# One-block Perceiver kernel: mean from four padded columns of the output product, norms by ScalarE's logarithm and exponential

### Which function is being tuned?

```python
def _layernorm(x, axis=-1, eps=1e-05):
    m = jnp.mean(x, axis=axis, keepdims=True)
    v = jnp.var(x, axis=axis, keepdims=True)
    return (x - m) / jnp.sqrt(v + eps)
...
        o = o * jax.lax.rsqrt(jnp.mean(o * o, axis=-1, keepdims=True) + EPS) * g_norm_weight
        o = o * (g * jax.nn.sigmoid(g))
        return o.reshape(b, n, h * dv) @ Wo
...
        scores = jax.nn.softmax(x @ wg, axis=-1)
        gates, idx = jax.lax.top_k(scores, k)
...
        h = jax.nn.silu(jnp.einsum('ecd,ehd->ech', disp, fc1_w) + fc1_b[:, None, :])
        y = jnp.einsum('ech,ehd->ecd', h, fc2_w) + fc2_b[:, None, :]
...
        return (res - mu) * jax.lax.rsqrt(var + 1e-05) * ln_gamma + ln_beta
...
    x = x + _L0_xattn_ref(_layernorm(x, axis=-1), ctx_1024, ...)
    x = x + _L0_attn_ref(_layernorm(x, axis=-1), ...)
    x = x + _L0_ffn_ref(_layernorm(x, axis=-1), ...)
```

### What was edited?

The second, third and last norms and the heads' norm no longer use GpSimd's power: ScalarE takes a logarithm and then the exponential of -0.5 times it (`deviation` and its two copies in place). For that its table set is changed ahead of the squares, back ahead of the experts' tanh, and changed again at the end. The routing weights get 4 more columns of -1/256, so that the output product has 268 columns and its last 4 hold minus the mean; ScalarE copies the logits and these columns to SBUF (`route`) and squares the row with the mean as its bias, and the third norm's bn_stats and bn_aggr are gone. The low half of the third norm's output, `xn_l`, goes from GpSimd to VectorE, behind the first one-hot. The product of output weights and routing weights is done for two heads ahead of attention times values and for two heads after it, where 6 `warm` matmuls stood. The copy of this product to `w_lo` goes behind the heads' norm.

```diff
@@ gpsimd
-                pool.wait_ge(var_ready, n + 1)
-                nc.gpsimd.tensor_tensor(stat[:, n, 9:10], stat[:, n, 8:9], minus_half[:, 0:1], ALU.pow).then_inc(rstd_ready, 1)
                 if n == 0:
...
@@
-                    pool.wait_ge(ms_ready, 1)
-                    nc.gpsimd.tensor_tensor(lstat[:, 2], lstat[:, 1], minus_half[:], ALU.pow).then_inc(lr_ready, 1)
                 if n == 2:
-                    pool.wait_ge(xn_ready, 3)
-                    low_part(xn_l[:], xn[:], xn_h[:]).then_inc(xn_split, 1)
+                    pool.wait_ge(rstd_ready, 3)
@@ scalar
+            def deviation(n, made):
+                act.wait_ge(aggr_ready, made)
+                act.wait_ge(eps_ready, 2)
+                link(nc.scalar.activation(stat[:, n, 8:9], stat[:, n, 7:8], ACT.Ln, bias=eps[:, 0:1]))
+                nc.scalar.activation(stat[:, n, 9:10], stat[:, n, 8:9], ACT.Exp, scale=-0.5).then_inc(rstd_ready, 1)
@@
+            deviation(1, 1)
             act.wait_ge(xnT_psum, 2)
@@
             nc.scalar.activation(silu[:], ps[:, 5], ACT.Tanh, scale=0.5).then_inc(gtanh_ready, 1)
-            act.wait_ge(w_lr_psum, 1)
-            copy(w_lo[:, :, D:D + E], ps[:, 0, 0:LH * E].rearrange("p (h e) -> p h e", e=E), w_lr_ready)
+            act.preload_act_table_set("natural_log_exp_and_others")
             for h in range(LH):
...
+            act.wait_ge(sq_ready, LH)
+            link(nc.scalar.activation(lstat[:, 1], lstat[:, 0], ACT.Ln, scale=4.0 / LDV, bias=eps[:, 1:2]))
+            nc.scalar.activation(lstat[:, 2], lstat[:, 1], ACT.Exp, scale=-0.5).then_inc(lr_ready, 1)
+            act.wait_ge(w_lr_psum, 1)
+            copy(w_lo[:, :, D:D + EX], ps[:, 0, 0:LH * EX].rearrange("p (h e) -> p h e", e=EX), w_lr_ready)
@@
+            act.wait_ge(lw_psum, 1)
+            copy(route[:], ps[:, 4, D:D + EX], route_ready)
+            act.wait_ge(route_ready, 1)
+            nc.scalar.activation(xn[:], ps[:, 4, 0:D], ACT.Square, bias=route[:, E:E + 1],
+                                 accum_out=stat[:, 2, 7:8]).then_inc(sqx_ready, 1)
+            act.wait_ge(sqx_ready, 1)
+            link(nc.scalar.activation(stat[:, 2, 8:9], stat[:, 2, 7:8], ACT.Ln, scale=1.0 / D, bias=eps[:, 0:1]))
+            nc.scalar.activation(stat[:, 2, 9:10], stat[:, 2, 8:9], ACT.Exp, scale=-0.5).then_inc(rstd_ready, 1)
             act.wait_ge(xc_ready, 1)
             act.wait_ge(rstd_ready, 3)
             nc.scalar.activation(xn_h[:], xc, ACT.Copy, scale=stat[:, 2, 9:10]).then_inc(xnh_ready, 1)
@@
             copy(xd[:, :, 0:P], ps[:, 6, 0:DC * P].rearrange("p (c n) -> p c n", c=DC), xd_ready)
+            act.preload_act_table_set("exp_and_others")
@@
+            act.preload_act_table_set("natural_log_exp_and_others")
+            deviation(3, 2)
@@ vector
-            dve.wait_ge(sq_ready, 4)
-            V.tensor_scalar(lstat[:, 1], lstat[:, 0], 4.0 / LDV, 4.0 * LN_EPS, ALU.mult, ALU.add).then_inc(ms_ready, 1)
@@
-            dve.wait_ge(lw_psum, 1)
-            logits = ps[:, 4, D:D + E]
+            dve.wait_ge(route_ready, 1)
+            logits = route[:, 0:E]
...
-            norm_stats(2, ps[:, 4, 0:D])
-            V.tensor_scalar(xc, ps[:, 4, 0:D], stat[:, 2, 6:7], None, ALU.subtract).then_inc(xc_ready, 1)
-            V.tensor_scalar(below[:], top[:], top[:, 0:1], None, ALU.subtract).then_inc(below_ready, 1)
+            dve.wait_ge(sqx_ready, 1)
+            V.tensor_scalar(xc, ps[:, 4, 0:D], route[:, E:E + 1], None, ALU.add).then_inc(xc_ready, 1)
@@
             one_hot(slice(0, P))
+            dve.wait_ge(xnh_ready, 1)
+            V.scalar_tensor_tensor(out=xn_l[:], in0=xc, scalar=stat[:, 2, 9:10], in1=xn_h[:].bitcast(F32), op0=ALU.mult,
+                                   op1=ALU.subtract).then_inc(xn_split, 1)
+            V.tensor_scalar(below[:], top[:], top[:, 0:1], None, ALU.subtract).then_inc(below_ready, 1)
@@ tensor
-            for h in range(LH):
-                for c in range(DC):
-                    last = MM(ps[:, 0, h * E:(h + 1) * E], w_loT[:, c, h * LDV:(h + 1) * LDV], w_rc[:, c], start=c == 0,
-                              stop=c == DC - 1)
-            last.then_inc(w_lr_psum, 1)
+            route_weights((0, 1))
...
-            MM(ps[:, 4, 0:D + E], eye, x1[:], start=True, stop=False)
-            warm(6, 1)
+            MM(ps[:, 4, 0:D + EX], eye, x1[:], start=True, stop=False)
+            route_weights((2, 3)).then_inc(w_lr_psum, 1)
@@
-                last = MM(ps[:, 4, 0:D + E], loT[:, h], w_lo[:, h], start=False, stop=h == LH - 1)
+                last = MM(ps[:, 4, 0:D + EX], loT[:, h], w_lo[:, h], start=False, stop=h == LH - 1)
```

More of the change, by code:

```diff
@@ L61 @@
 N_TOK = B * S
+EX = E + 4
 CAP = 2 * int(1.25 * ((N_TOK + E - 1) // E))
@@ L118, in block_kernel @@
         minus_half = keep("minus_half", [P, LH])
+        eps = keep("eps", [P, 2])
         warmer = keep("warmer", [P, 512], BF16)
@@ L122, in block_kernel @@
         x0 = keep("x0", [P, D])
-        x1 = keep("x1", [P, D + E])
+        x1 = keep("x1", [P, D + EX])
         x2 = keep("x2", [P, D])
@@ L135, in block_kernel @@
         w_lg = keep("w_lg", [P, DC, LH * LDV])
-        w_lo = keep("w_lo", [P, LH, D + E])
+        w_lo = keep("w_lo", [P, LH, D + EX])
         w_loT = keep("w_loT", [P, DC, LH * LDV])
-        w_rc = keep("w_rc", [P, DC, E])
+        w_rc = keep("w_rc", [P, DC, EX])
+        route = keep("route", [P, EX])
         w_gk1 = keep("w_gk1", [P, DC, LR])
@@ L236, in block_kernel @@
         half_ready = sem("half_ready")
+        eps_ready = sem("eps_ready")
+        aggr_ready = sem("aggr_ready")
         warmer_ready = sem("warmer_ready")
@@ L316, in block_kernel @@
         sq_ready = sem("sq_ready")
-        ms_ready = sem("ms_ready")
         lr_ready = sem("lr_ready")
@@ L330, in block_kernel @@
         xc_ready = sem("xc_ready")
+        route_ready = sem("route_ready")
+        sqx_ready = sem("sqx_ready")
+        std_ready = sem("std_ready")
         xnh_ready = sem("xnh_ready")
@@ L472, in _ @@
             nc.gpsimd.memset(minus_half[:], -0.5).then_inc(half_ready, 1)
+            nc.gpsimd.memset(eps[:, 0:1], LN_EPS).then_inc(eps_ready, 1)
+            nc.gpsimd.memset(eps[:, 1:2], 4.0 * LN_EPS).then_inc(eps_ready, 1)
             pool.wait_ge(half_ready, 1)
@@ L500, in _ @@
             for n in range(3):
-                pool.wait_ge(var_ready, n + 1)
-                nc.gpsimd.tensor_tensor(stat[:, n, 9:10], stat[:, n, 8:9], minus_half[:, 0:1], ALU.pow).then_inc(rstd_ready, 1)
                 if n == 0:
+                    pool.wait_ge(var_ready, 1)
+                    nc.gpsimd.tensor_tensor(stat[:, 0, 9:10], stat[:, 0, 8:9], minus_half[:, 0:1],
+                                            ALU.pow).then_inc(rstd_ready, 1)
                     split_wk(1)
@@ L520, in _ @@
                     pool.wait_ge(wo_psum, 1)
+                    nc.gpsimd.memset(w_rc[:, :, E:EX], -1.0 / D).then_inc(w_rc_ready, 1)
                     nc.gpsimd.memset(lowT[:], 1.0).then_inc(zero_ready, 1)
@@ L531, in _ @@
                                                 ALU.mult).then_inc(kx_pool, 1)
-                    pool.wait_ge(ms_ready, 1)
-                    nc.gpsimd.tensor_tensor(lstat[:, 2], lstat[:, 1], minus_half[:], ALU.pow).then_inc(lr_ready, 1)
                 if n == 2:
-                    pool.wait_ge(xn_ready, 3)
-                    low_part(xn_l[:], xn[:], xn_h[:]).then_inc(xn_split, 1)
+                    pool.wait_ge(rstd_ready, 3)
                     nc.gpsimd.memset(hT[:].rearrange("p n c e s -> p (n c e) s")[:, :, CAP:SLOTS], 0.0).then_inc(zero_ready, 1)
-            pool.wait_ge(var_ready, 4)
-            nc.gpsimd.tensor_tensor(stat[:, 3, 9:10], stat[:, 3, 8:9], minus_half[:, 0:1], ALU.pow).then_inc(rstd_ready, 1)
         @block.scalar
@@ L631, in _ @@
                          ps[:, mix_bank(half, g)].rearrange("p (h q) -> p h q", q=S), mixT_last)
+            deviation(1, 1)
             act.wait_ge(xnT_psum, 2)
             copy(xnT[:], ps[:, 0, 0:DC * P].rearrange("p (c t) -> p c t", c=DC), xnT_ready)
+            nc.scalar.activation(stat[:, 1, 10:11], stat[:, 1, 8:9], ACT.Exp, scale=0.5).then_inc(std_ready, 1)
             act.wait_ge(logit_psum, 1)
@@ L716, in norm_stats @@
                 link(V.bn_stats(stat[:, n, 0:6], src))
+                if n:
+                    V.bn_aggr(stat[:, n, 6:8], stat[:, n, 0:6]).then_inc(aggr_ready, 1)
+                    return
                 link(V.bn_aggr(stat[:, n, 6:8], stat[:, n, 0:6]))
@@ L864, in _ @@
             V.tensor_copy(x1[:, 0:D], ps[:, 2, 0:D]).then_inc(x1_ready, 1)
+            V.tensor_scalar(x1[:, D + E:D + EX], stat[:, 1, 6:7].broadcast_to([P, EX - E]), -1.0, None, ALU.mult).then_inc(x1_ready, 1)
             dve.wait_ge(low_psum, 1)
@@ L868, in _ @@
             dve.wait_ge(colsum_psum, 1)
-            V.scalar_tensor_tensor(out=w_rc[:], in0=ps[:, 4, 0:E].unsqueeze(1).broadcast_to([P, DC, E]), scalar=-1.0 / D,
```

(22 more changed lines are left out.)

### What did one profiled run look like?

The page is one execution under the profiler, slowest core; times in us unless marked ns, Lnnn a source line. Parts: engine busy times, 40 slices in busy tenths (PEclk is TensorE's granted clock), DMA queues, the critical chain, the costliest instruction groups (busy, mean ns, idle before and its releaser), DMA issues.

```text
span 206.1 us, 4175 instructions
## 1 busy us (share of the span) xinstructions
PE 193.1 (94%) x1642; PEld 148.0 (72%) x1644; DVE 143.2 (69%) x253; ACT 118.7 (58%) x223; POOL 35.1 (17%) x43
## 2 busy tenths in 40 slices
PE   7797999899999999999999999999998799999991
PEld 2597789788998899988998767857685244645560
DVE  2359989889897999989978699634872927214313
ACT  2479789878977798778977645006532322322300
POOL 2196004031050220401302000020401300000001
PEclk9999999999999999999999999999999999999999
DMA  6996397992002030010000896999999500000000
GB/s 200 368 333 123 112 248 231 303 319 102 3 13 92 0 102 3 0 54 0 5 0 2 266 388 180 380 378 379 379 378 378 161 0 3 0 0 0 3 2 25
DMA packets 19668, 30.46 MB, mean 148 GB/s; under 512 B 1969, under 2 KB 13634, under 8 KB 19650
## 3 DMA queue, kind: packets, MB, share of 16 engines
q1 hardware_dynamic: 19506, 30.14, 44.2%
q10 hardware_dynamic: 144, 0.07, 0.1%
HBM read 30.07 MB, written 0.13 MB: 147 GB/s over the span
## 4 chain that ended last, share of the span: by engine, by line
PE 59%; issue 21%; DVE 12%; DMA 3%; ACT 2%; POOL 2%; SPq 1%; POOLq 0%; ACTq 0%
PE ps L1054 36%; PE ps L1088 6%; DVE keys L765 4%; DMA mixT<-in_Wq 3%; PE ps L1130 2%; PE ps L1144 2%; DVE ex_l L725 2%; DVE ex_sum L787 1%; PE ps L1277 1%; DVE q_two L756 1%; PE ps L1244 1%; PE ps L1116 1%; PE ps L1325 1%; PE ps L1154 1%; PE ps L1260 1%
## 5 line engine op out<-in xcount | busy, mean ns | idle before, releaser
L765 DVE SCALAR_TENSOR_TENSOR keys<-ps,keys 64x512 f16<-64x512 f32 x64 | 44.1, 689 | 2.2 <-ACT keys L584 0.2
L584 ACT ACTIVATE keys<-ps 64x512 f16<-64x512 f32 x64 | 37.9, 592 | 1.8
L1054 PE MATMUL ps<-ctxT_h,w_k_h 128*128 128x256 f32 x128 | 37.8, 295 | 0.5 <-DVE keys L765 0.5
L1054 PE MATMUL ps<-ctxT_h,w_k_l 128*128 128x256 f32 x128 | 36.2, 282 | 0.0
L1054 PE MATMUL ps<-ctxT_l,w_k_h 128*128 128x256 f32 x128 | 36.1, 282 | 0.0
L725 DVE TENSOR_TENSOR ex_l<-ps,ex_h 128x512 fp32r<-128x512 f32 x32 | 22.0, 687 | 9.1 <-ACT ps L607 9.0
L606 ACT ACTIVATE ex_h<-ps 128x512 fp32r<-128x512 f32 x32 | 19.0, 595 | 15.0 <-PE ps L1088 14.8
L1054 PE MATMUL ps<-ex_h,ctx_h 128*128 128x512 f32 x64 | 25.4, 398 | 0.0
L1054 PE MATMUL ps<-ex_l,ctx_h 128*128 128x512 f32 x64 | 25.1, 392 | 0.0
L1054 PEld LDWEIGHTS ps<-ctxT_h,w_k_h 128*128 128x128 f32 x128 | 24.4, 191 | 1.0 <-issue 0.9
L1054 PE MATMUL ps<-ex_h,ctx_l 128*128 128x512 f32 x64 | 24.9, 389 | 0.0
(11 more groups left out here) (193 smaller groups left out, 263.8 us busy)
## 6 DMA issues: line engine op xcount, KB each, us to landing
w<-in_fc1T SPq DMA_DIRECT2D x8, 1024.0 KB, 12.5
w<-in_fc SPq DMA_DIRECT2D x8, 1024.0 KB, 12.3
stage_t<-in_ctxT SPq DMA_DIRECT2D x8, 256.0 KB, 3.0
stage_n<-in_ctx SPq DMA_DIRECT2D x8, 256.0 KB, 2.6
mixT<-in_Wq SPq DMA_DIRECT2D x2, 512.0 KB, 4.7
w_k_stage<-in_Wk SPq DMA_DIRECT2D x4, 256.0 KB, 6.3
w_v<-in_Wkv SPq DMA_DIRECT2D x1, 1024.0 KB, 7.3
w_out<-in_Wout SPq DMA_DIRECT2D x1, 1024.0 KB, 10.2
```

Source lines behind the costliest of these rows:

```text
L584: nc.scalar.activation(keys[rows, u % 2, PK * i:PK * (i + 1), r], full[rows].rearrange("p (j n) -> p j n", j=PK), ACT.Copy, scale=UNIT).th ...
L765: V.scalar_tensor_tensor(out=keys[other, u % 2, PK * i:PK * (i + 1), r], in0=ps[mine, K_BANK + kp % 2].rearrange("p (j n) -> p j n", j=PK) ...
L1054: last = MM(dst, lhs[i], rhs[j], start=start and m == 0, stop=stop and m == len(parts) - 1)
```

### How long did it take before?

| what | us from the span's start |
|---|---|
| second norm: bn_aggr ends, power starts, normalise starts, ends | 135.20, 135.47, 136.06, 136.61 |
| heads: last masked copy into att ends (line 920) | 152.22 |
| heads: first square, last sum read, norm times gain starts (lines 665, 935) | 153.75, 154.89, 156.22 |
| output product ends (line 1325) | 159.75 |
| routing: `pick` ends, `place` starts, first one-hot ends | 160.43, 161.62, 162.87 |
| third norm: power ends, `xn_h`, `xn`, `xn_l` end | 161.81, 162.41, 162.95, 163.75 |
| first dispatch matmul (line 1338) | 163.81 |
| last norm: bn_aggr ends, last operation starts (line 1031) | 202.50, 203.42 |
| busy share over the span | PE 94%, DVE 69%, ACT 58%, POOL 17% |

### Faster or slower?

The kernel now needs 0.97% less time.

The changed kernel takes 205.88 us (median of 20 executions, 204.46 to 207.88), the kernel before 207.89 us (20 executions, 207.31 to 208.96): ratio 0.9903, 95% interval 0.9883 to 0.9922, with the two slowest of the changed kernel's executions left out of the ratio. The profiled execution took 205.43 us, its span is 203.3 us, 2.8 us less than before.

A forecast was written before the change was run, and what follows sets the result against it. From 134.5 to 163.8 us, and in its last microsecond, the kernel was taken as a serial chain whose savings reach the end. Gains 0.05 + 0.3 + 0.85 + 1.0 - 0.03 + 0.35 = 2.5 us gave 205.4 us, range 204.7 to 206.5.

The forecast's parts named there:

- Second norm: From bn_aggr to the transposes: ScalarE's pair shortens the norm, but eight fillers hold TensorE until 136.60 us; gain 0.05 us.
- Heads, ahead of the squares: From silu's tanh to the heads' squares: half the product leaves the path, the table load spoils most; gain 0.3 us.
- The 0.85 itself: Ahead of attention times values: moving half of the 1.85 us product off the path could make values ready 0.85 us earlier.
- Heads' norm: Behind the heads' squares: scaling and GpSimd's power become two ScalarE operations, 0.45 us together; gain 0.85 us.
- last norm: Kernel's end, bn_aggr to last operation: 0.92 us becomes about 0.56, one VectorE pass beside ScalarE's pair; gain 0.35 us.
- Third norm: Output product's end to first dispatch: 4.05 us becomes 3.05, with xn_l on VectorE behind the first one-hot; gain 1.0 us.
- Four more columns: Output product: the extra columns cost 0.03 us.
- the strongest way to lose: Without six fillers the clock halves in TensorE's wait, slowing output and first expert products: about 210 us; slower given 0.05.

### Why was the prediction right, and where it was off?

**The main cause.** The kernel got faster because a serial chain of small operations on VectorE, ScalarE and GpSimd became 2.51 us shorter: 2.25 us ahead of the expert stage (0.22 in the second norm, 0.36 and 0.72 ahead of and behind the heads' squares, 0.98 between output product and dispatch, less 0.03 for the wider product), and 0.26 us in the last norm. The expert stage itself, 38.04 us from the first dispatch to the last norm, is the same in both profiles, so all that was saved ahead of it came through to the end. The prediction said this, with 2.5 us; the 12 of 20 executions with a mean clock of 0.996 or more have a median of 205.44 us against the 205.4 forecast. The median of all, 205.88, lies 0.44 us above that, because in the other 8, to go by their mean clocks of 0.989 to 0.992, the clock falls, at 1.7 us each. That the sum came out so close is partly luck: two gains were forecast 0.23 us too small together (second norm 0.17, heads' squares 0.06) and three 0.24 us too large (heads' norm 0.13, third norm 0.02, last norm 0.09), and the fall of the clock, which took 0.44 us from the median, stood in the sum at nothing.

**Second norm: forecast 0.05 us, measured 0.22.** The step that failed is that the eight fillers ahead of the transposes would hold TensorE until 136.60 us, as 0.06 us between the two seemed to say. The trace before had recorded 7 of 8 of these matmuls, with modelled ends, and it named another releaser: VectorE's normalise ended at 136.61 us, and the transposes' weight load started at 136.65, after 0.55 us of idleness that this norm's output (`xn`) had ended. So the norm held the transposes, and not the fillers. With the norm 0.26 us faster (0.86 to 0.60 us from bn_aggr to normalise) the transposes came 0.22 us earlier, still inside the fillers' modelled time.

**Heads, ahead of the squares: forecast 0.3, measured 0.36.** The reason held. Taking half of the routing weights' product off the path, for which 0.85 us was forecast, freed TensorE, but the table load, 1.28 us straight between tanh and squares, then held the squares: with the power back on GpSimd and no load there, the first square started 0.97 us behind the tanh's end in place of 1.31. The 0.85 itself was too large: the half product costs 0.66 us of TensorE's path, probably since the product of attention and values then waits for the last masked copy on VectorE, which ended at 151.72 us, 0.11 ahead of its first weight load. With the whole product back ahead of the values the squares came 0.32 us later. The Trainium skill, ScalarE: Activation LUTs, What ACT_TABLE_LOAD costs, gives 1283 ns for the load and about 1380 ns more for a drain at every switch. The load's own time agrees with the trace. The drain doesn't show here, and the measurement decides: tanh ended at 151.61 us, the load ran from 151.63 to 152.91, and the square started at 152.92.

**Heads' norm: forecast 0.85, measured 0.72; last norm: forecast 0.35, measured 0.26.** Right mechanism, size off. Both terms took 0.20 us for either ScalarE operation, from a copy. The exponentials took 0.20, the logarithms 0.29 to 0.30: they have their epsilon as a column in SBUF. That it is the column and not the function is borne out by the routing's exponential, which has a column as its scale and took 0.30 us on 128x8. The same section of that page gives about 93 ns more for each such operand, and the rows here agree, with 0.09 to 0.10. So a pair costs 0.53 us with the handover between the two. On balance, the heads' power on ScalarE was worth 0.39 us: 0.73 between squares and VectorE, less 0.34 for the table load.

**Third norm: forecast 1.0, measured 0.98.** VectorE's chain of pick, places, one-hot and `xn_l` releases the dispatch, and not the norm's own values: `xn_h` had ended at 160.19 us, 0.57 us before `xn_l` started. With bn_stats and bn_aggr back on VectorE this stretch took 3.50 us, against 3.06 with the mean from the padded columns and 4.04 before: the columns, with the squares on ScalarE that go with them, gave 0.44 and the rest of the change 0.54. Four more columns cost 0.03 us, as forecast. The load back to tanh's set, 162.40 to 163.68 us, ended ahead of the copy at 164.42 that ScalarE does next, and cost nothing.

**The clock: named as the strongest way to lose, with the wrong price and no share in the sum.** The prediction priced the fall at some 4.6 us, to 210 us, with the first expert products slowed as well, and gave all slower outcomes 0.05. It happened often and was small, and the step that failed is that the first expert products would be slow too. With the 6 fillers gone that had stood in TensorE's wait for the heads' norm, TensorE did 0.17 to 0.24 us of work between 154 and 155 us; in some executions the granted clock then stood at 0.50 (1.2 GHz) from about 156.3 to 159.7 us, the output product took 3.74 us in place of 2.07, and the clock was back ahead of the expert stage, which kept its 38.04 us. That is 1.67 us on the path, against 1.71 between the medians of the two groups of executions. The Trainium skill, TensorE: Matmul & The Clock Gate, Part 1, has the gate pass half of the clock's pulses when the engine has been idle, and the trace agrees on the level, 0.50. That the fillers decide it was shown both ways on one chip: the kernel before without its 6 fillers went from none of 17 executions at a clock of 0.992 or less to 9 of 12 and took 209.42 us against 208.12; the changed kernel with 4 fillers put into its idle time went from 5 of 6 to none of 5 and took 205.69 us against 206.88. Why one execution falls and the next, with the same idle time, doesn't, no run here settles.

### What carries over to other kernels?

On a serial chain, price each small operation by an instruction of the same operands (0.20 us without, 0.30 with a column as bias), and ask of a freed stretch which wait comes next: here a table load and, it seems, a masked copy took more than half of the 0.85 us that moving half of the product was to give (0.32 was left). A filler matmul in a wait is part of the design. When a change shortens, moves or replaces it, put as much back as fits into the new wait, and look at the granted clock of every execution, since one profile may miss a fall that 8 of 20 executions have.

### What did the runs show of the hardware?

- The clock's fall is an affair of single executions: the same kernel, with the same timeline up to the output product (21.83 us behind the second norm's start in both), once kept 1.00 and once went to 0.50 from about 156.3 to 159.7 us. Its mean clock tells the two apart (0.997 and 0.990), though such a stretch at half speed moves it by less than a hundredth. The stretch behind TensorE's last matmul moves it too: the profile of the kernel with 4 fillers has a mean of 0.995, and its clock stood at 1.00 from 134 to 200 us. So a mean between 0.990 and 0.995 tells less than the stretches do; the fall itself was seen in profiles with 0.986 to 0.990.
- At half clock the output product, 8 matmuls of 268 columns, took 1.8 times its time (3.74 against 2.07 us), and the fall came when TensorE had been at work again for about 1.3 us (from 154.99 to about 156.3), not during its wait. In the two other profiles with a fall it came 0.65 us (heads' power on GpSimd, from 154.79) and 0.95 us (kernel before without its 6 fillers, from 157.23) behind the end of the wait, and the waits themselves were 0.83, 1.2 and 2.0 us long.
- Ends of the fillers are modelled: TensorE moved on 0.17 us ahead of the end that the timeline gives for them (transposes at 136.19, fillers to 136.36).
